# Graph network, last layer's wide heads: the division by the softmax sums moved from the attention rows to the aggregate

**Profile.** The page is one execution under the profiler, slowest core; times in us unless marked ns, Lnnn a source line. Parts: engine busy times, 40 slices in busy tenths (PEclk is TensorE's granted clock), DMA queues, the critical chain, the costliest instruction groups (busy, mean ns, idle before and its releaser), DMA issues.

```text
span 1674.9 us, 27209 instructions
## 1 busy us (share of the span) xinstructions
PE 1501.3 (90%) x10185; PEld 1455.3 (87%) x10185; DVE 888.4 (53%) x2109; ACT 592.9 (35%) x1220; POOL 543.8 (32%) x675
## 2 busy tenths in 40 slices
PE   4978999997798889998899999999999999876797
PEld 3758988997798889998899999999999999876697
DVE  6787776397367872335523223132232395479832
ACT  3335544323244443322422222222223022268731
POOL 3245233243242332423222332323234233153322
PEclk9989999998999999998999999999999999899998
DMA  2222111462222311323111122212126332211122
GB/s 94 85 79 66 33 45 45 124 201 78 94 75 68 95 51 39 90 89 104 45 30 57 49 61 62 60 33 77 40 60 195 102 98 77 76 39 35 36 63 84
DMA packets 95199, 122.93 MB, mean 73 GB/s; under 512 B 10681, under 2 KB 78600, under 8 KB 95069
## 3 DMA queue, kind: packets, MB, share of 16 engines
q1 hardware_dynamic: 73714, 75.06, 15.4%
q10 hardware_dynamic: 21355, 46.14, 8.7%
HBM read 105.52 MB, written 11.78 MB: 70 GB/s over the span
## 4 chain that ended last, share of the span: by engine, by line
PE 58%; DVE 17%; issue 8%; DMA 6%; ACT 6%; POOL 3%; DVEq 1%; ACTq 0%; POOLq 0%
PE ps L1076 32%; PE ps L1303 7%; PE ps L1191 5%; PE ps L1285 4%; PE ps L1148 3%; DMA xl<-x_scratch 2%; DVE prob L2391 2%; PE ps L1347 2%; PE ps L1324 2%; DVE w_junk L2278 1%; POOL pairs L1442 1%; DVE junk L2336 1%; DVE w_junk L2255 1%; DVE Hg L1928 1%; DMA x_first<-in_x 1%
## 5 line engine op out<-in xcount | busy, mean ns | idle before, releaser
L1442 POOL TENSOR_TENSOR pairs<-stage,pairs 128x256 fp32r<-128x256 f32 (+2 forms) x472 | 383.5, 830 | 695.0 <-ACT pairs L1528 694.1
L1076 PE MATMUL ps<-pairs,XB 128*125 128x256 f32 (+4 forms) x2820 | 401.8, 303 | 16.9 <-DVE XB L1928 5.7
L1076 PEld LDWEIGHTS ps<-pairs,XB 128*125 128x125 f32 x2820 | 390.3, 194 | 20.2 <-DVE XB L1928 6.5
L1076 PE MATMUL ps<-pairs,XA 128*125 128x256 f32 (+4 forms) x2565 | 367.9, 304 | 9.0 <-DVE Hl L1928 3.2
L1076 PEld LDWEIGHTS ps<-pairs,XA 128*125 128x125 f32 (+1 forms) x2565 | 360.5, 188 | 11.6 <-issue 4.7
L1528 ACT ACTIVATE pairs<-stage 128x256 fp32r<-128x256 f32 (+2 forms) x472 | 186.9, 419 | 450.7 <-PE ps L1076 324.7
L1928 DVE TENSOR_TENSOR Hl<-ps,Hl 125x768 fp32r<-125x768 f32 (+3 forms) x57 | 43.6, 818 | 239.6 <-ACT Hl L1625 239.6
L1191 PE MATMUL ps<-AT,Hg 125*128 125x314 f32 (+1 forms) x1080 | 165.3, 314 | 3.6 <-DVE rl L2428 1.8
L1191 PEld LDWEIGHTS ps<-AT,Hg 125*128 125x128 f32 (+1 forms) x1080 | 160.9, 190 | 4.5 <-issue 2.6
L1483 POOL TENSOR_SCALAR prob<-prob,rden 125x625 f32<-125x625 f32 x80 | 79.1, 989 | 192.0 <-DVE rden L2407 191.9
L1148 PE MATMUL ps<-ident,prob 125*125 125x125 f32 x475 | 75.3, 296 | 45.5 <-POOL prob L1483 16.0
(11 more groups left out here) (246 smaller groups left out, 1731.4 us busy)
## 6 DMA issues: line engine op xcount, KB each, us to landing
stage<-in_W SPq DMA_DIRECT2D x228, 128.0 KB, 2.4
stage<-in_rel SPq DMA_DIRECT2D x99, 192.0 KB, 2.4
w_rows<-in_W ACTq DMA_DIRECT2D x24, 256.0 KB, 3.9
stage<-in_root SPq DMA_DIRECT2D x91, 64.0 KB, 1.8
x_scratch<-xo ACTq DMA_DIRECT2D x15, 375.0 KB
xl<-x_scratch ACTq DMA_DIRECT2D x15, 375.0 KB
stage<-in_rel SPq DMA_DIRECT2D x42, 128.0 KB, 2.1
held_rows<-in_W ACTq DMA_DIRECT2D x12, 384.0 KB, 3.8
```

The lines of the kernel that those rows point to most:

```text
L1076: last = mm(o, X[:rows, xi, a, P * (s0 + t):P * (s0 + t) + m], pair(n, b, w), start=k == 0 and i == 0 and t * pitch % BANK == 0, stop=k == ...
L1442: nc.gpsimd.tensor_tensor(pair(n, 1), staged(n), pair(n, 0).bitcast(F32), ALU.subtract).then_inc(*up("weights_lo", "weights lo", n))
```

**Timings so far.**

- time, median of 3 runs: 1676.12 us (1675.34 to 1678.4)
- profiled execution, its own time: 1676.7 us
- span of the profile: 1674.9 us
- busy: TensorE, VectorE, ScalarE, GpSimd: 90%, 53%, 35%, 32%
- wide heads of the last layer, about: 1475 to 1600 us of the span
- busy in 1475 to 1600 us: PE, DVE, ACT, POOL: 91.04, 99.47, 91.81, 46.01 us
- DVE reciprocals L2407 in 1511.2 to 1580 us: 25, 150 ns each

**Task.**

```python
h = (x @ W).reshape(N, heads, d_out)                  # heads = 8, d_out = 96 in the last layer
as_n = jnp.einsum('nhd,hd->nh', h, a_src)
ad_n = jnp.einsum('nhd,hd->nh', h, a_dst)
e = jax.nn.leaky_relu(as_n[src] + ad_n[dst], 0.2)
ex = jnp.exp(e - segment_max(e, dst)[dst])
denom = jax.ops.segment_sum(ex, dst, num_segments=N)
alpha = ex / (denom[dst] + 1e-16)
out = segment_sum(alpha[:, :, None] * h[src], dst, num_segments=N).reshape(N, heads * d_out)
h = jax.nn.elu(out + b)                               # then a second GAT layer with one head of 768
```

**Modification.** In the wide heads of the last layer alone, the attention tiles stay unscaled. ScalarE writes the sums of a head's five tiles into the columns of `totals`; VectorE takes one reciprocal of all five (`sums`); TensorE transposes the five columns, each broadcast to 96, into a row of 625 per partition (`spread_sums`); ScalarE copies it to `shares`; and VectorE multiplies the aggregate by it (`divide`) out of PSUM into `rl`, from which the ELU then reads. The aggregate's PSUM is free after `divide`, where it was free after `elu_sum`. GpSimd's scaling and the single reciprocals remain in the other layers.

```diff
--- before.py
+++ after.py
@@ -384,14 +384,19 @@
                 yield ("elu_high", l, h - 2, 0)
             if d == 2 and h + 1 < heads:
                 yield ("spread", l, h + 1)
+            if h and d == 1:
+                yield ("sums", l, h - 1)
+            if h and d == 3:
+                yield ("spread_sums", l, h - 1)
             if h and d == 4:
                 yield ("aggregate", l, h - 1, 0)
             if h > 1 and d == 0:
                 yield ("aggregate_rest", l, h - 2, 0)
             if h > 1 and d == 1:
+                yield ("divide", l, h - 2, 0)
                 yield ("elu", l, h - 2, 0)
         h = heads - 1
-        yield from (("aggregate", l, h, 0), ("aggregate_rest", l, h, 0), ("elu", l, h, 0), ("elu_sum", l, h, 0), ("elu_high", l, h, 0))
+        yield from (("aggregate", l, h, 0), ("aggregate_rest", l, h, 0), ("divide", l, h, 0), ("elu", l, h, 0), ("elu_sum", l, h, 0), ("elu_high", l, h, 0))
     else:
         yield from wide_heads(l)
     h = heads
@@ -691,7 +696,7 @@
                  "bounds_step", "bounds", "count_rows", "edge_sums", "graph", "pool_const", "pool_step",
                  "x_added", "embed", "embed_hi", "mean_step", "log_counts", "log_mask",
                  "repeats", "repeat_step", "clones", "degree_rows", "stage_root", "stage_step",
-                 "columns", "weighed", "weighed_hi", "weighed_lo"]
+                 "inverse_sums", "shares", "divided", "columns", "weighed", "weighed_hi", "weighed_lo"]
         names += [f"onehot{i}" for i in range(SLOTS)] + [f"onehot_used{i}" for i in range(SLOTS)]
         names += [f"x_first{d}" for d in range(NT)]
         dmas = ([f"weight_in{i}" for i in range(LOADS)] + [f"x_in{i}" for i in range(2)]
@@ -727,6 +732,10 @@
         oscores = og
         asb = sg("asb", [P, 2, NP], F32, 2 * NP * 4)
         ab = sg("ab", [P, 2, 2, WMAX], F32, 4 * WMAX * 4)
+        shares = sb("shares", [96, 2, NP], F32, oscores + 2 * NP * 4)
+        totals = sb("totals", [P, 2, NT], F32, oscores + 4 * NP * 4)
+        inverse = sb("inverse", [P, 2, NT], F32, oscores + 4 * NP * 4 + 64)
+        assert 2 * NP * 4 + 128 + 32 <= 4 * 4 * WMAX
         mx = sg("mx", [P, NT], F32, 32)
         den = sg("den", [P, NT], F32, 32)
         rden = sg("rden", [P, NT], F32, 32)
@@ -1136,6 +1145,13 @@
                         last = nc.tensor.transpose(slot(q)[:P, 128 * j:128 * j + P],
                                                    asad[:, hb, 0, j:j + 1].to_broadcast([P, P]), ident[:P, :P])
                     last.then_inc(*up("psum_filled", "filled", *s))
+                elif kind == "spread_sums":
+                    q = acquire(*s)
+                    pe.wait_ge(*at("inverse sums", *s[1:]))
+                    for j in range(NT):
+                        last = nc.tensor.transpose(slot(q)[:96, 128 * j:128 * j + P],
+                                                   inverse[:, s[2] % 2, j:j + 1].to_broadcast([P, 96]), ident[:P, :P])
+                    last.then_inc(*up("psum_filled", "filled", *s))
                 elif kind in ("attention_T", "mean_T"):
 
                     M = prob if kind == "attention_T" else mean
@@ -1477,7 +1493,7 @@
             for s in STEPS:
                 kind = s[0]
                 split_lo(split_limit(s))
-                if kind == "softmax" and s[2] < GAT_HEADS[s[1]][0]:
+                if kind == "softmax" and s[1] < 3 and s[2] < GAT_HEADS[s[1]][0]:
                     l, h, d = s[1:]
                     pool.wait_ge(*at("rden", soft_order[s[1:]]))
                     nc.gpsimd.tensor_scalar(prob[:, d, :N], prob[:, d, :N], rden[:, d:d + 1], 1.0, ALU.mult,
@@ -1750,9 +1766,13 @@
                     l, h, d = s[1:]
                     n = soft_order[s[1:]]
                     act.wait_ge(*at("masked", n))
+                    whole = l == 3 and h < GAT_HEADS[3][0]
+                    if whole and h >= 2:
+                        act.wait_ge(*at("inverse sums", l, h - 2))
+                    total = totals[:, h % 2, d:d + 1] if whole else den[:, d:d + 1]
                     A(prob[:, d, :N + 1], prob[:, d, :N + 1], ACT.Exp, bias=mx[:, d:d + 1], scale=-1.0,
-                      accum_out=den[:, d:d + 1]).then_inc(*up("exp_ready", "exp", n))
-                    if h == GAT_HEADS[l][0]:
+                      accum_out=total).then_inc(*up("exp_ready", "exp", n))
+                    if whole or h == GAT_HEADS[l][0]:
                         G.same(("exp", n), "rows ready", "attention_T", l, h, d)
                 elif kind == "attention_T":
                     l, h, d = s[1:]
@@ -1793,6 +1813,27 @@
                       slot(fill_of[s])[:, :NT * 128].rearrange("p (j c) -> p j c", j=NT)[:, :, :P],
                       ACT.Copy).then_inc(*up("degree_rows", "degree rows", s[1]))
                     G.same(("degree rows", s[1]), "free", fill_of[s])
+                elif kind == "spread_sums":
+                    l, h = s[1:]
+                    act.wait_ge(*at("filled", *s))
+                    if h >= 2:
+                        act.wait_ge(*at("divided", agg_order[l, h - 2, 0]))
+                    A(shares[:, h % 2, :N].rearrange("p (j c) -> p j c", j=NT),
+                      slot(fill_of[s])[:96, :NT * 128].rearrange("p (j c) -> p j c", j=NT)[:, :, :P],
+                      ACT.Copy).then_inc(*up("shares", "shares", h))
+                    G.same(("shares", h), "free", fill_of[s])
+                elif kind == "elu" and s[1] == 3:
+                    l, h, f = s[1:]
+                    n = agg_order[s[1:]]
+                    act.wait_ge(*at("b1 in", l))
+                    act.wait_ge(*at("divided", n))
+                    if n >= 2:
+                        act.wait_ge(*at("elu sum", n - 2))
+                    if h == 0:
+                        for b in range(2):
+                            act.wait_ge(*at("x stored", xr["row_part", 1, NT - 1] - b))
+                    A(mn[:96, n % 2, :], rl[:96, n % 2, :], ACT.Exp, bias=b1t[:96, h:h + 1]).then_inc(
+                        *up("elu_exp", "elu exp", n))
                 elif kind == "elu":
                     l, h, f = s[1:]
                     n = agg_order[s[1:]]
@@ -2052,7 +2093,7 @@
             for s in STEPS:
                 kind = s[0]
                 if kind not in ("mask_rows", "score_rows", "softmax", "attention_T", "aggregate", "elu", "elu_high", "combine", "relation_sum", "part", "att_minus",
-                                "split", "early", "late", "spread", "split_to", "norm_T", "norm_rows", "group") or (kind == "attention_T" and s[1] < 3):
+                                "split", "early", "late", "spread", "spread_sums", "sums", "split_to", "norm_T", "norm_rows", "group") or (kind == "attention_T" and s[1] < 3):
                     finish_tile()
                 if kind == "load_x":
                     i = xr[s]
@@ -2403,8 +2444,31 @@
 
                     l, h, d = s[1:]
                     n = soft_order[s[1:]]
+                    if l == 3 and h < GAT_HEADS[3][0]:
+                        continue
                     dve.wait_ge(*at("exp", n))
                     V.reciprocal(rden[:, d:d + 1], den[:, d:d + 1]).then_inc(*up("prob_step", "rden", n))
+                elif kind == "sums":
+                    l, h = s[1:]
+                    dve.wait_ge(*at("exp", soft_order[l, h, NT - 1]))
+                    if h >= 2:
+                        dve.wait_ge(*at("filled", "spread_sums", l, h - 2))
+                    V.reciprocal(inverse[:, h % 2, :], totals[:, h % 2, :]).then_inc(
+                        *up("inverse_sums", "inverse sums", l, h))
+                elif kind == "divide":
+                    l, h, f = s[1:]
+                    n = agg_order[s[1:]]
+                    q = fill_of[("aggregate", *s[1:])]
+                    dve.wait_ge(*at("shares", h))
+                    dve.wait_ge(*at("filled", "aggregate", *s[1:]))
+                    if h >= 2:
+                        dve.wait_ge(*at("x2 hi", n - 2))
+                    if h == 0:
+                        for b in range(2):
+                            dve.wait_ge(*at("x stored", xr["row_part", 1, NT - 1] - b))
+                    V.tensor_tensor(h2(rl[:96, n % 2, :]), halves(q, 96), h2(shares[:, h % 2, :]), ALU.mult).then_inc(
+                        *up("divided", "divided", n))
+                    G.same(("divided", n), "free", q)
                 elif kind == "attention_T":
                     if not by_pe(s):
                         transposed_lo(s, att_of(*s[1:3]), "att")
@@ -2425,10 +2489,12 @@
                     bcol = 4 * h + f if l < 3 else h
                     dve.wait_ge(*at("b1 in", l))
                     dve.wait_ge(*at("elu min", n))
-                    V.scalar_tensor_tensor(out=h2(rl[:m, n % 2, :]), in0=halves(q, m), scalar=b1t[:m, bcol:bcol + 1],
+                    found = h2(rl[:m, n % 2, :]) if l == 3 else halves(q, m)
```

(5 more changed lines are left out.)

**After the run.** Run time went up by 1.2%.

The changed kernel took 1693.48 us (median; 1692.86 to 1702.47) against 1675.73 us for the kernel before in the same comparison: ratio 1.0118, 95% interval 1.0094 to 1.0143. It is slower by about 1.2%, where 0.3% faster was forecast. The profiled execution took 1693.59 us with a span of 1691.8 us, 16.9 us longer than the span before.

A forecast was written before the change was run, and what follows sets the result against it. VectorE's order of work was taken to bound the wide heads: 1.9 - 0.86 - 0.5 = about 0.55 us saved per head, 3.3 us over six steady heads, plus about 2 us at the first and last, giving 1671 us, range 1667 to 1677.

The forecast's parts named there:

- Taking GpSimd's scaling away frees VectorE: Last layer's wide heads: faster VectorE passes without GpSimd's scaling and fewer reciprocals take about 1.9 us per head off VectorE's order.
- The multiplication of the aggregate costs 0.86 us: Each wide head: one added 96x628 multiplication on VectorE, priced as the mask pass, 0.86 us.
- VectorE then waits 0.87 us for the ELU's exponential: Ahead of the ELU: a whole exponential, 0.67 us plus about 0.2 us hand-over, instead of 0.33 us; 0.5 us more.
- Five transposes and a copy go to engines that have room: Each wide head: five small transposes and a copy of some 0.7 us on TensorE and ScalarE, adding nothing to the sum.
- strongest way to the other side: ScalarE falls behind with copy and wait, four PSUM slots hold TensorE up: 0.5 us more per head, about 1680 us.
- VectorE's order sets the beat: Steady wide heads: VectorE, busy 13.28 of 13.75 us, sets the beat; about 0.55 us saved per head, 3.3 us over six.
- 2 us more at the first heads and the last: First and last wide heads: about 2 us further saving, as the scaling stands on the chain of waits there.

**Why the prediction was wrong.**

The main cause: the row of reciprocal sums is an eighth user of four PSUM slots in each head, which puts the aggregate into the slot that holds the next head's spread scores. The forecast had priced the making of that row, five transposes and a copy, at nothing, as work for engines with room. The aggregate must now wait for ScalarE's copies of the scores, the slot turns pieces of two heads into one ring in series, and TensorE drops to its lower clock for part of each head; a head takes 16.9 us instead of 13.9. Giving the aggregate another slot, with every operation of the change kept, brought the time back to that of the kernel before (ratio 1.0006, 0.9988 to 1.0023). Putting the aggregate of the kernel before into the spread scores' slot, with no operation added or moved, made it 0.92% slower (0.57 to 1.27%), against 1.18% for the change.

- **Taking GpSimd's scaling away frees VectorE: right, and well sized.** The forecast counted 1.9 us per head off VectorE's work: faster passes without GpSimd beside them, and one reciprocal for five. By the means of the groups before and after, the five mask passes fell from 986 to 866 ns, the five score passes from 848 to 805 ns, the tiny product from 565 to 170 ns, the minimum from 867 to 483 ns, and one reciprocal of 181 ns stands for five of 150 ns: 0.6 + 0.2 + 0.4 + 0.4 + 0.6 = 2.2 us. The Trainium skill's page "SBUF — State Buffer", section "SBUF: two separate sides", has GpSimd share one pair of ports with some forms of VectorE's instructions, among them those with two inputs from SBUF, under an exclusive lock held for a whole instruction. The trace agrees: a mask pass beside a scaling took 1.39 us, and 0.87 us with the scaling gone.
- **The multiplication of the aggregate costs 0.86 us: right.** It measured 0.81 us. **VectorE then waits 0.87 us for the ELU's exponential: a little small where the slot is free, much too small in the changed kernel.** The 0.67 us in it was a piece of the chain of waits, cut where the chain took it up; a whole exponential took 0.77 us before and 0.81 us after. The wait was 2.2 us a head in the changed kernel, and 5.3 us in five heads, 1.1 us each, with the aggregate in another slot.
- **Five transposes and a copy go to engines that have room: the step that failed.** They were priced at nothing, by busy time, as room on TensorE and ScalarE. They also need a place in PSUM, and that place moved another product's. The prediction named one more user of the four slots as its strongest way to the other side, but with ScalarE falling behind under the copy and one more wait, at 0.5 us more per head and some 1680 us. ScalarE still had room: it was busy for 49.57 of 68.80 us, against 57.94 before. The head grew by 3.0 us, from 13.86 to 16.90. The order of the fills is in the code, and counting 7 and 8 against 4 would have shown whose slot the aggregate takes.
- **VectorE's order sets the beat, so the 0.55 us that it saves per head comes off the time: this failed too.** With the slot conflict gone VectorE was busy for 60.51 of 68.80 us, 88% instead of 96%, and a head still took 14.3 us against 13.9. The chain of waits of that run goes through ScalarE and TensorE, the added transposes (L1152) among them:

```profile
1540.01 0.79 ACT prob L1775 x2
1540.81 0.59 ACT XB L1675
1541.40 0.14 issue
1541.53 0.86 PE ps L1173 x2
1542.40 1.15 PE ps L1164 x5
1543.55 1.04 PE ps L1152 x5
1544.59 1.05 PE ps L1164 x5
1545.64 0.60 PE ps L1209 x2
```

So the forecast gain of 0.3% did not come back with the slot: the whole change with the slot conflict removed is level with the kernel before. With the transposes and the copy left out as well (a constant row, so no division by the sums) the ratio was 0.9977 (0.9962 to 0.9993). The difference of the two, 1.0006 - 0.9977 = 0.0029, about 5 us, is by the medians what the row costs to make, where the forecast had nothing.

The traces place part of that. From the first mask pass of the wide heads to the end, the kernel before took 209.3 us, the change with the slot conflict removed 212.0 us, and the one with the constant row 209.1 us. In this last trace the steady heads took 14.0 us each, no less than before, and the forecast of 2 us more at the first heads and the last shows as about 1 us in all. So the 0.55 us saved per steady head is seen in no trace, also not where the row is free; where the 0.23% of that run comes from stays open. In both traces the granted clock was lower than before (0.89 and 0.90 in 1511.2 to 1580 us, against 0.99), which may be where VectorE's saving went; no run tried that.

The part of the lower clock in the loss was not tried by itself either. In the changed kernel the first half of the aggregate took 3.79, 4.24, 3.37, 4.24 and 4.24 us in heads 1 to 5, with a granted clock of 0.50 to 0.51 (1.2 GHz) where it took 4.24, and the second half 2.16 us at 1.00, the upper level (2.4 GHz); in the kernel before the first half takes 2.17 us on the chain of waits. In the mean the first half grew by 1.8 us of the 3.0 us per head. Before the clock fell, TensorE had been busy for 0.58 of 1.50 us and 1.66 of 3.50 us (1556.7 to 1561.7 us of the changed kernel's trace), waiting for ScalarE between small groups of matmuls. The kernel before kept 0.99 in its heads and had 0.70 with the same instructions once the slot was shared, so the fall follows from the shared slot; how much of the loss would be left at the upper clock stays open.

**What to carry to other kernels.**

Where buffers are taken in turn from a ring, adding one user per round is a change to every other user's neighbour: count the fills per round against the number of slots, and write down whose slot each one takes and who empties it, before pricing the added work. When a wait appears whose releaser has no data for the waiter, look for a shared buffer, and test it by passing over one slot in the old kernel and in the new; it moves no work. And a saving on the busiest engine counts only as far as the round trips of the others allow: look at what they hand each other within one beat.

**What was not expected of the hardware.**

A wait of 0.8 to 2.2 us per head came with a lower granted clock, 0.70 to 0.79 over the heads instead of 0.99. In the kernel before with the shared slot the wait was 0.78 us, and the 15 matmuls behind it took 4.24 us instead of 2.17, so the loss on TensorE's own rows is larger than the wait that is named.
